# Sorted token rows of 136 values instead of 260, with the residual base remade by VectorE

### Which function is being tuned?

```
def slconv(h, adj, W):  return (adj * adj) @ (h @ W)           # per graph
y  = x + slconv(relu(slconv(relu(slconv(layernorm(x), W1)), W2)), W3)   # 128 -> 256 -> 512 -> 128
t  = layernorm(y)                                               # the tokens
p  = softmax(t @ router.T);  two best experts, weights w0 + w1 = 1
out = y + t + sum over the two experts of w * (gelu(t @ w1[e] + b1[e]) @ w2[e] + b2[e])
```

### What does the change do?

A row now holds the normed token (128), its mean, its spread, the two weights, the token's number and padding: 136 values, 544 bytes. GpSimd no longer adds the 128x512 base of a group; it computes the spread plus one, four values per partition. VectorE makes the base of each block as normed * (spread + 1) + mean, into a tile of its own (two buffers), ahead of its wait for the block's outputs. The rows written, the empty rows and the rows read back all have the new length. The last group's dense base is as before.

```
-    ROW = 2 * F + 4
-    W_AT = 2 * F
-    ID_AT = 2 * F + TOP
+    ROW = F + 8
+    MEAN_AT = F
+    SPREAD_AT = F + 1
+    W_AT = F + 2
+    ID_AT = W_AT + TOP
...
             def residual(group):
+
+                pool.wait_ge(rstd2_done, group + 1)
+                nc.gpsimd.tensor_tensor(spread2[:], var2[:], rstd2[:], ALU.mult).then_inc(spread_done, 1)
                 pool.wait_ge(xhat2_done, group + 1)
                 to = rows[group % ROW_BUFS]
-                nc.gpsimd.tensor_tensor(to[:, :, F:2 * F], x1[:], to[:, :, 0:F], ALU.add).then_inc(base_done, 1)
+                nc.gpsimd.tensor_copy(to[:, :, MEAN_AT], moments2[:, :, 0])
+                pool.wait_ge(spread_done, group + 1)
+                nc.gpsimd.tensor_tensor(to[:, :, SPREAD_AT], spread2[:], one[:], ALU.add).then_inc(base_done, 1)
...
             def block_weigh(j):
                 r = j % BLOCK_BUFS
                 y = block_y_ps[j % 2]
+                dve.wait_ge(block_rows_loaded[r], block_landed(j))
+                nc.vector.tensor_scalar(block_base[j % 2][:], block_rows[r][:, 0:F],
+                                        block_rows[r][:, SPREAD_AT:SPREAD_AT + 1],
+                                        block_rows[r][:, MEAN_AT:MEAN_AT + 1], ALU.mult,
+                                        ALU.add).then_inc(block_base_ready, 1)
                 dve.wait_ge(block_y_product, j + 1)
                 if j >= 1:
                     dve.wait_ge(block_done, j)
+                dve.wait_ge(block_base_ready, j + 1)
                 nc.vector.scalar_tensor_tensor(block_sum[:], y[:, 0:F], block_rows[r][:, W_AT:W_AT + 1],
-                                               block_rows[r][:, F:2 * F], ALU.mult, ALU.add).then_inc(block_half, 1)
+                                               block_base[j % 2][:], ALU.mult, ALU.add).then_inc(block_half, 1)
                 dve.wait_ge(block_half, j + 1)
```

More of the change, by code:

```diff
@@ L116, in gnn_moe_kernel @@
         eps = sb("eps", [P, B])
+        one = sb("one", [P, B])
         euler = sb("euler", [P, B])
@@ L161, in gnn_moe_kernel @@
         rstd2 = sb("rstd2", [P, B])
+        spread2 = sb("spread2", [P, B])
         rows = [sb(f"rows{i}", [P, B, ROW]) for i in range(ROW_BUFS)]
@@ L205, in gnn_moe_kernel @@
         block_hid = [sb(f"block_hid{i}", [P, TOP * P]) for i in range(2)]
+        block_base = [sb(f"block_base{i}", [P, F]) for i in range(2)]
         block_sum = sb("block_sum", [P, F])
@@ L287, in gnn_moe_kernel @@
         xhat2_done = sem("xhat2_done")
+        spread_done = sem("spread_done")
         base_done = sem("base_done")
@@ L321, in gnn_moe_kernel @@
         block_y_product = sem("block_y_product")
+        block_base_ready = sem("block_base_ready")
         block_half = sem("block_half")
@@ L466, in _ @@
             nc.gpsimd.memset(eps[:], EPS)
+            nc.gpsimd.memset(one[:], 1.0)
             nc.gpsimd.memset(euler[:], 2.718281828459045)
```

### What does the profiler show before the change?

One profiled execution on the slowest core, in us unless ns is written; L12 is line 12 of the kernel. 1 busy time (PEld: TensorE's weight loads), 2 busy tenths in 40 slices (PEclk: granted clock), 3 DMA queues, 4 the chain that ended last, 5 costly groups with the idle time before them and its releaser, 6 DMA issues.

```text
span 416.0 us, 9343 instructions
## 1 busy us (share of the span) xinstructions
PE 380.1 (91%) x2771; PEld 346.3 (83%) x2771; DVE 243.9 (59%) x1114; ACT 213.4 (51%) x511; POOL 235.9 (57%) x332
## 2 busy tenths in 40 slices
PE   5599999999999999999999999979789799999970
PEld 5488989989989989989989988868678599999970
DVE  2615277577577577567577557699445455566550
ACT  2245545545545545545544544455356466676650
POOL 5171246465565465465465453566767457677671
PEclk9999999999999999999999999999999999999996
DMA  6029002022022022022021011686898789888810
GB/s 211 2 72 341 27 26 78 14 65 78 20 59 78 14 65 77 14 65 78 14 64 53 13 41 51 186 250 193 262 306 235 209 251 266 239 225 240 225 27 0
DMA packets 42799, 49.24 MB, mean 118 GB/s; under 512 B 6865, under 2 KB 37266, under 8 KB 42747
## 3 DMA queue, kind: packets, MB, share of 16 engines
q1 hardware_dynamic: 35070, 34.84, 30.6%
q0 software_dynamic: 5664, 11.94, 8.0%
q10 hardware_dynamic: 2016, 1.86, 1.3%
HBM read 32.53 MB, written 17.85 MB: 121 GB/s over the span
## 4 chain that ended last, share of the span: by engine, by line
PE 79%; DVE 5%; SPq 5%; issue 3%; ACTq 2%; DMA 2%; POOL 1%; ACT 1%; POOLq 0%; DVEq 0%
PE chain_ps L1061 13%; PE pair_ps L1013 8%; PE pair_ps L1014 7%; PE pair_ps L1015 7%; PE pair_ps L1041 7%; PE pair_ps L1124 6%; PE h_ps L1111 6%; PE ax_ps L1022 3%; PE route_ps L1082 3%; PE h_ps L1031 3%; PE h_ps L1033 2%; PE h_ps L1032 2%; PE ax_ps L1102 2%; PE pair_ps L1120 2%; PE turn_ps L1074 1%
## 5 line engine op out<-in xcount | busy, mean ns | idle before, releaser
L545 POOL DMA_INDIRECT out_dram<-block_out,block_rows x87 | 85.3, 981 | 37.4 <-DVE block_out L826 19.3
L536 POOL DMA_INDIRECT sorted_rows<-rows,dest x60 | 58.8, 980 | 67.3 <-DVE dest L739 53.6
L934 ACT ACTIVATE h_t<-pair_ps 128x512 f32<-128x512 f32 x64 | 38.3, 598 | 86.8 <-PE pair_ps L1015 84.8
L1061 PE MATMUL chain_ps<-w_sb,h_t 128*128 128x128 f32 x512 | 67.5, 275 | 0.0
L1061 PEld LDWEIGHTS chain_ps<-w_sb,h_t 128*128 128x128 f32 x512 | 64.8, 191 | 2.8
L958 ACT ACTIVATE block_hid<-h_ps,block_up 128x128 f32<-128x128 f32 x174 | 54.4, 365 | 12.8 <-PE h_ps L1111 12.0
L1013 PE MATMUL pair_ps<-ah_hi,w_hi 128*128 128x512 f32 x128 | 55.4, 433 | 4.0 <-DVE a_lo L594 3.3
L821 DVE SCALAR_TENSOR_TENSOR block_sum<-pair_ps,block_rows 128x128 f32<-128x128 f32 x87 | 30.4, 350 | 45.2 <-PE pair_ps L1124 42.6
L1124 PE MATMUL pair_ps<-down_sb,block_hid 128*128 x348 | 54.5, 279 | 0.4 <-ACT block_hid L958 0.4
L1111 PE MATMUL h_ps<-block_xt,block_up 128*128 128x128 f32 x348 | 53.9, 278 | 0.0
L1014 PE MATMUL pair_ps<-ah_lo,w_hi 128*128 128x512 f32 x128 | 50.9, 397 | 0.0
(11 more groups left out here) (161 smaller groups left out, 735.6 us busy)
## 6 DMA issues: line engine op xcount, KB each, us to landing
block_rows<-sorted_rows SPq DMA_DIRECT2D x87, 130.0 KB, 3.0
block_up<-in_pair_up SPq DMA_DIRECT2D x87, 129.0 KB
x_sb<-in_x SPq DMA_DIRECT2D x16, 256.0 KB, 3.1
down_sb<-in_pair_down SPq DMA_DIRECT2D x1, 3584.0 KB, 15.1
sorted_rows<-empty_rows SPq DMA_DIRECT2D x15, 130.0 KB, 4.6
sorted_rows<-empty_rows ACTq DMA_DIRECT2D x14, 130.0 KB
out_dram<-block_out,block_rows POOLq DMA_INDIRECT x87, 3.3
sorted_rows<-rows,dest POOLq DMA_INDIRECT x60, 2.7
```

Of the source, the lines that this page charges most:

```text
L536: nc.gpsimd.indirect_dma_start(out=sorted_rows, out_offset=bass.IndirectOffsetOnAxis(ap=dest[group % 2][:, b:b + 1], axis=0), in_=rows[r][ ...
L545: nc.gpsimd.indirect_dma_start(out=out, out_offset=bass.IndirectOffsetOnAxis(ap=block_rows[r][:, ID_AT:ID_AT + 1].bitcast(u32), axis=0), i ...
L934: nc.scalar.activation(h2_t[:, j, :], pair_ps[j % 2][:], ACT.Relu).then_inc(h2_ready, 1)
L1061: last = nc.tensor.matmul(chain_ps[:, b * F:(b + 1) * F], h2_t[:, j, b * P:(b + 1) * P], w3_sb[:, j, :], start=(j == 0 and b == 0), stop=( ...
```

### How fast was the old version?

| | before |
|---|---|
| median of 3 runs | 418.77 us (418.62 to 419.15) |
| profiled execution, its own time | 417.74 us |
| its span | 416.0 us |
| TensorE busy | 380.1 us (91%) |
| VectorE busy | 243.9 us (59%) |
| ScalarE busy | 213.4 us (51%) |
| GpSimd busy | 235.9 us (57%) |
| DMA | 49.24 MB, mean 118 GB/s |

### Did it help?

Change in run time: +0.74%.

| | before | after |
|---|---|---|
| median | 418.96 us (418.62 to 419.56, 4 runs) | 421.98 us (421.90 to 423.81, 4 runs) |
| ratio to before | | 1.0074 (95% interval 1.0049 to 1.0098) |
| span of the profiled execution | 416.0 us | 422.1 us |
| TensorE, VectorE busy | 380.1, 243.9 us | 384.7, 268.3 us |
| ScalarE, GpSimd busy | 213.4, 235.9 us | 213.6, 225.5 us |

The profiled execution is the longest of the four (423.81 us); the other three took 421.90 to 422.01 us. A second profile, under the experiments, is of an execution of 422.17 us.

The account below looks back on a forecast made before the run. The prediction took TensorE to bound the graph stage and the blocks from about 335 us on, with gaps only from 265 to 335 us. Sum: 418.8 + 2.7 - 1.0 - 1.2 + 0.2 = 419.5 us, range 416.9 to 421.5 us.

Parts of the forecast that it names:

- The early term: Chain from 270 to 286 us: one more 0.34 us VectorE operation in each of the first eight blocks adds 2.7 us.
- The late term: Late blocks: VectorE needs 1.04 us per block, about what TensorE needs, dense experts give room; adds 0.2 us.
- The gains: Stretch 265 to 335 us: relieved full DMA engines give 1 us, a fifth of two chain landings (2.58, 3.78 us) 1.2 us.
- The main rival of the prediction: Gaps from 295 to 335 us: full DMA engines' fault, some 5 us go, ending at 417.0 us; faster by over 0.2%: 0.35.
- nothing would change in the graph stage: Graph stage: TensorE bounds it, so half the row bytes and shorter GpSimd work buy nothing there.

### Why the prediction had the right sign and missed the time

The forecast was 419.5 us (416.9 to 421.5 us), with a chance of 0.48 for slower. The kernel took 421.98 us (ratio 1.0074), outside the range, and the loss of 3.0 us is about four times the predicted one. The change makes the residual base of each of the 87 blocks on VectorE, by one more 128x128 operation per block; "the base" is this operation below.

**The main cause is the new VectorE operation, and most of its cost the eight that stand in VectorE's serial program between 270 and 290 us.** With the base left out of the first eight blocks alone the kernel took 418.58 us, and the changed kernel 421.98 us, 3.4 us more. The span from the last group's residual sum to the end of the second block list is 16.02 us before, 19.77 us in the changed kernel and 16.02 us with the eight left out.

**The early term, one more operation of 0.34 us in each of the first eight blocks, 2.7 us: right in mechanism, somewhat small.** It measured 3.1 us (419.82 us with the base in the first eight blocks alone, 416.69 us with none) to 3.4 us. The operation costs more than its own length where something waits for it: from the start of a base to the start of the operation that waits for it (`block_sum`, the first half of the block's weighing) are 0.47 us, 0.34 us of its own and 0.13 us of handover. Eight of them are 3.7 us; one took the place of a gap of 0.2 us that was there before, and from the last group's residual sum to the end of the second list a repeat of the changed kernel (421.91 us) takes 3.4 us more than the kernel before (19.46 against 16.02 us). The first trace takes 3.75 us more, and two of its eight bases took 0.39 and 0.62 us. TensorE's lower clock there (0.78 from 275 to 280 us, 1.00 before) did not add to it: each of the eight `block_sum` starts 0.10 to 0.15 us behind the end of its own base.

**The late term, 0.2 us for the base in the other 79 blocks: this step failed.** The prediction added the busy times of a block's three VectorE operations, 1.04 us, named the gaps between them small without giving them a size, and took the dense experts to give VectorE room. TensorE's turn per block is 1.11 us in the traces. But each of the three waits for one of the others, and the turn measured 1.13 us with the handovers. Ahead of `block_sum` VectorE waited for TensorE 46 times, 23.6 us in all, from 336 to 404 us in the kernel before, and 11 times, 5.0 us, from 340 to 412 us in the repeat of the changed kernel. With the base left out of the late 79 blocks alone the kernel took 419.82 us, 2.1 us below the changed one. Put in the gap between the two halves of the block before, the very same operations cost 1.45 us less (420.46 against 421.91 us). This term alone, at 1.9 to 2.1 us instead of 0.2, moves the forecast from 419.5 to about 421.3 us. The traces place 0.6 to 1.0 us of it between blocks 36 and 76, as 40 turns of 1.13 instead of 1.11 us would have it; where the rest falls was not settled.

**The gains, 1.0 us from relieved DMA engines and 1.2 us from two shorter landings on the chain, 2.2 us: about right in sum.** The short rows without any base took 416.69 us against 419.52 us of the kernel before on the same chip, a gain of 2.8 us (by its interval 1.5 to 3.9 us), in which GpSimd's shorter work is contained. Of the two landings the one of the last fill fell from 2.58 to 1.61 us, and the one of a block's rows stayed (3.78 and 3.79 us) in the changed kernel's trace: 1.0 us together, all of it from the first. What else moved is the load of the DMA engines, whose share from 290 to 310 us fell from 0.93 to 0.72 in the kernel without the base, while TensorE's busy time there rose from 14.99 to 16.55 us, at a mean clock of 0.91 instead of 1.00. That this load is what gave the rest is argued, not shown.

**The main rival of the prediction, a faster kernel,** supposed that some 5 us of gaps were the full DMA engines' and would go. All that the change gave back was 2.8 us, of which 2.0 us fall between blocks 16 and 36 in the trace without the base, and the cost of the operation, 4 to 5 us, was over it (4.1 us added to the kernel before, 5.0 us as the sum of its two parts). That nothing would change in the graph stage was right: TensorE was busy 218.69 us between 20 and 240 us before and after.

The sum with the measured terms is 418.8 + 3.1 + 1.9 - 2.8 = 421.0 us, 1.0 us below the 421.98 us measured. Of this, 0.7 us is the kernel before itself, which took 419.52 us beside the parts and 418.8 us in the forecast; the remaining 0.3 us was not settled.

### What carries over to other kernels?

Where an engine works through a serial program, price a new operation by its whole stay there, up to the start of what waits for it (here 0.47 us for one of 0.34 us), once for each time that the engine is what the kernel waits for, and ask how often that is before asking how busy the engine is: eight of 87 operations carried more than half of the cost. Where an engine has a turn per block (one round of its work for a block), compare the turn with its handovers (1.13 us), not the sum of its busy times (1.04 us), with the turn of the bounding engine (1.11 us); an operation that nothing yet waits for belongs in the gap between two dependent ones. Work that is moved off a sparse engine (GpSimd has 10 us less to do, and the graph stage got no shorter) is paid for where it arrives.

### What did the runs show of the hardware that was not expected?

VectorE's new operation ends late beside GpSimd's indirect stores, and only at one phase of them. In the repeat of the changed kernel, the last blocks on VectorE and on GpSimd:

```profile
404.22 0.50 DVE L832 TENSOR_SCALAR block_base<-block_rows 128x128 f32<-128x128 f32 x1
404.85 0.35 DVE L840 SCALAR_TENSOR_TENSOR block_sum<-pair_ps,block_rows,block_base 128x128 f32<-128x128 f32 x1
405.23 0.35 DVE L845 SCALAR_TENSOR_TENSOR block_out<-pair_ps,block_rows,block_sum 128x128 f32<-128x128 f32 x1
405.50 0.50 DVE L832 TENSOR_SCALAR block_base<-block_rows 128x128 f32<-128x128 f32 x1
```

```profile
403.69 0.98 POOL L558 DMA_INDIRECT out_dram<-block_out,block_rows  x1 [0.30 <-issue]
404.97 0.98 POOL L558 DMA_INDIRECT out_dram<-block_out,block_rows  x1 [0.30 <-issue]
```

The operation takes 0.50 us here instead of 0.34, and ends 0.05 us after GpSimd's instruction ends (404.72 against 404.67 us, 406.00 against 405.95 us). Of its 87 instances in this trace, all 15 that took 0.40 us or more began 0.42 to 0.63 us into a store of 0.98 us, and ended 0.04 to 0.05 us behind it. The ones that began 0.01 to 0.40 us into a store took their 0.34 us (one 0.32 us), with the store under way, and so did the 14 that began 0.73 to 0.97 us into one and ended after it. So what was put off until just behind a store is an operation that would otherwise have ended 0.76 to 0.97 us into it. In the first trace of the changed kernel block 7 met this, with 0.62 us; block 5's 0.39 us began before a store and stays unexplained. The two halves of the weighing, which read the block's outputs from PSUM, took 349 to 353 ns throughout. Once held so, VectorE keeps step with GpSimd: its turn is 1.28 us for the last blocks, which is the turn of the stores. This costs no time at the end, as the stores run behind VectorE anyway. With the operation placed between the halves the last blocks did not fall into this step.

The Trainium skill, "SBUF — State Buffer", section "Who interferes with whom", says that a `tensor_scalar` of VectorE that runs in a two-port mode and GpSimd contend for a shared pair of SBUF ports, and that the later of the two is fully blocked for the whole instruction of the other. The trace agrees that one delays the other, by up to 0.3 us, and does not agree with the whole instruction: operations that began 0.01 to 0.40 us or 0.73 to 0.97 us into a store of 0.98 us ran beside it at their usual 0.34 us. That the operation does run in such a mode is not shown by any run here.

TensorE's clock dropped in the changed kernel at places where it had not before: a mean granted clock of 0.78 from 275 to 280 us and 0.66 from 290 to 295 us and from 305 to 310 us in one trace, 0.80 and 0.86 from 280 to 290 us and 0.66 from 330 to 335 us in the other. TensorE had been busy 2.7 to 3.9 of 5 us in these windows or in the ones just before (3.34 us from 275 us, 3.14 from 285 and 2.68 from 300 us in the first trace). In the kernel before TensorE was busy 2.91 us from 295 to 300 us, and the clock stayed at 1.00 from 270 to 335 us. Executions of the same kernel differ in where this falls, which is one reason why a single pair of spans (416.0 and 422.1 us) overstated the loss of 3.0 us: between blocks 8 and 16 the first trace of the changed kernel loses 2.0 us, and the repeat nothing.
